# Another order for the opening of a causal attention stage: first key and query ahead, key rotated by VectorE, later sequences prepared in the first groups

**Trace summary.** One profiled execution on the slowest core, in us unless ns is written; L12 is line 12 of the kernel. 1 busy time (PEld: TensorE's weight loads), 2 busy tenths in 40 slices (PEclk: granted clock), 3 DMA queues, 4 the chain that ended last, 5 costly groups with the idle time before them and its releaser, 6 DMA issues. The chain is left out here.

```text
span 1282.8 us, 28258 instructions
## 1 busy us (share of the span) xinstructions
PE 954.0 (74%) x10886; PEld 744.1 (58%) x10886; DVE 984.6 (77%) x2194; ACT 674.2 (53%) x1281; POOL 754.2 (59%) x406
## 2 busy tenths in 40 slices
PE   3555221499996579999899999998999630299997
PEld 1221120398896236666666667666767530199996
DVE  5598778578886448888988888888888668578876
ACT  2786220143341357777777878777877440044342
POOL 0364200444430499999999999999999000254450
PEclk9898555599999579999999999999999855599999
DMA  8000020111110139999999999999999720011111
GB/s 310 1 0 1 1 70 0 28 31 32 28 28 2 49 69 180 178 176 175 170 181 181 174 163 175 177 173 173 176 175 169 125 71 0 18 34 47 33 49 34
DMA packets 319524, 123.72 MB, mean 96 GB/s; under 512 B 292640, under 2 KB 310048, under 8 KB 319136
## 3 DMA queue, kind: packets, MB, share of 16 engines
q1 hardware_dynamic: 315296, 112.99, 48.8%
q0 software_dynamic: 4096, 8.92, 3.0%
HBM read 18.84 MB, written 6.55 MB: 20 GB/s over the span
## 5 line engine op out<-in xcount | busy, mean ns | idle before, releaser
L906 POOL DMA_INDIRECT xg<-xn,idx x128 | 142.8, 1116 | 260.4 <-DVE y_lo L1028 115.0
L1254 PE MATMUL psO<-v_hi,pT_hi 128*128 128x128 f16 x1152 | 202.5, 220 | 17.5 <-DMA pT_lo<-p_lo 14.6
L1262 DVE TENSOR_REDUCE nmax<-psS 128x1 f32<-128x1024 f32 (+7 forms) x256 | 182.3, 748 | 27.4 <-PE psS L1205 27.4
L1254 PE MATMUL psO<-v_hi,pT_lo 128*128 128x128 f16 x1152 | 202.4, 220 | 0.0
L1254 PE MATMUL psO<-v_lo,pT_hi 128*128 128x128 f16 x1152 | 202.3, 220 | 0.0
L1307 ACT ACTIVATE psS<-psS,nmax 128x1024 f32<-128x1024 f32 (+7 forms) x256 | 184.2, 723 | 12.7 <-DVE nmax L1262 12.6
L1270 DVE TENSOR_TENSOR p_lo<-psS,p_hi 128x1024 f16<-128x1024 f32 x144 | 173.3, 1203 | 0.1
L1315 ACT ACTIVATE p_hi<-psS 128x1024 f16<-128x1024 f32 x144 | 147.2, 1022 | 4.9 <-DMA pT_lo<-p_lo 4.3
L1203 PE MATMUL psS<-qk_hi,qk_hi 128*128 128x512 f16 (+3 forms) x384 | 126.0, 328 | 31.1 <-POOL qk_lo L1481 20.2
L1472 POOL TENSOR_TENSOR turned<-straight,cos 128x1024 f32<-128x1024 f32 x48 | 113.0, 2354 | 54.9 <-ACT straight L1324 54.9
L1254 PEld LDWEIGHTS psO<-v_hi,pT_hi 128*128 128x128 f16 x1152 | 113.3, 98 | 33.2 <-DMA pT_lo<-p_lo 22.6
(11 more groups left out here) (230 smaller groups left out, 2885.9 us busy)
## 6 DMA issues: line engine op xcount, KB each, us to landing
swapped<-straight SPq DMA_DIRECT2D x96, 256.0 KB, 4.3
xn<-xs SPq DMA_DIRECT2D x8, 544.0 KB, 5.6
w_raw<-in_w SPq DMA_DIRECT2D x2, 2048.0 KB, 10.5
pT_lo<-p_lo SPq DMA_TRANSPOSE x144, 3.5
x<-in_x SPq DMA_DIRECT2D x4, 512.0 KB, 5.2
xg<-xn,idx POOLq DMA_INDIRECT x128, 2.7
pT_hi<-p_hi SPq DMA_TRANSPOSE x128, 3.7
out<-x SPq DMA_DIRECT2D x4, 512.0 KB, 3.2
```

What stands on the lines that cost most here:

```text
L906: pool.indirect_dma_start(xg[n % XB][:, c, :], None, xn_dram, bass.IndirectOffsetOnAxis(ap=idx[:, c, n:n + 1], axis=0)).then_inc(s_xg[n % ...
L1254: last = pe.matmul(psO[:, z * P:(z + 1) * P], p[:, at + i, :], v[r][:, i, cols], start=(i == 0 and m == 0), stop=(i == q and m == 2))
L1262: last = nc.vector.reduce_max(nmax[:, u, z:z + 1], bank_of(u)[:, columns(at, q)], AX_X, negate=True)
```

**Starting point.**

| what | before |
|---|---|
| time, median of 3 runs | 1289.44 us (1282.68 to 1290.98) |
| the profiled execution's own time, and its span | 1284.61 us, 1282.8 us |
| busy in the span: PE, DVE, ACT, POOL | 954.0, 984.6, 674.2, 754.2 us |
| busy in 500 to 600 us: PE, DVE, ACT, POOL | 91.99, 83.68, 76.81, 98.67 us |
| busy in 800 to 900 us: PE, DVE, ACT, POOL | 89.95, 83.99, 75.15, 98.59 us |
| granted TensorE clock, 420 to 440, 440 to 460, 460 to 490, 500 to 600 us | 0.50, 0.59, 0.90, 1.00 |

**Reference program.**

```python
def _L0_attn_b_ref(hidden_states, Wq, Wk, Wv, Wo):
    B, T, HID = (16, 64, 128)
    NH, NKV, D = (8, 4, 128)
    b, t, _ = hidden_states.shape          # 4, 1024
    q = (hidden_states @ Wq).reshape(b, t, NH, D).transpose(0, 2, 1, 3)
    k = (hidden_states @ Wk).reshape(b, t, NKV, D).transpose(0, 2, 1, 3)
    v = (hidden_states @ Wv).reshape(b, t, NKV, D).transpose(0, 2, 1, 3)
    ...
    q = q * cos + _rotate_half(q) * sin
    k = k * cos + _rotate_half(k) * sin
    k = jnp.repeat(k, groups, axis=1)
    v = jnp.repeat(v, groups, axis=1)
    attn = jnp.einsum('bhtd,bhsd->bhts', q, k) * scale
    attn = jnp.where(causal, -jnp.inf, attn)
    attn = jax.nn.softmax(attn, axis=-1)
    out = jnp.einsum('bhts,bhsd->bhtd', attn, v)
    out = out.transpose(0, 2, 1, 3).reshape(b, t, NH * D)
    return out @ Wo

x = x + _L0_attn_a_ref(_layernorm(x, axis=-1), ...)
x = x + _L0_ffn_ref(_layernorm(x, axis=-1), ...)
x = x + _L0_attn_b_ref(_layernorm(x, axis=-1), ...)
x = x + _L0_ffn_ref(_layernorm(x, axis=-1), ...)
```

**Patch.** The first sequence is normalised alone and turned in score bank 0; its first key and first query are projected whole into banks 1 and 2 and copied whole. VectorE rotates that key. GpSimd begins with the first query, in two halves. The product of value and output weights comes after them, and ScalarE's square root ahead of all its other work. The first three units of scores alternate with the value halves and the next group's key. Sequences 1 to 3 are normalised by ScalarE in the first three groups, split there, and turned by DMA transposes.

```diff
-    halves = [(0, i, h) for i in range(PROJ) for h in range(2)] + [(1, 0, 0), (1, 0, 1)] + ...
+    OPENED = GROUP
+    halves = [(0, i, h) for i in range(OPENED, PROJ) for h in range(2)] + [(1, 0, 0), (1, 0, 1)] + ...
...
+        def rows_at(u):
+            b, k = (u - 2) // PER + 1, (u - 2) % PER
+            return (b, k) if 0 < b < B else (0, 0)
...
             def _(pe):
+                need(pe, s_xs, T)
+                for t in range(T):
+                    last = pe.transpose(psS[0][:, t * P:(t + 1) * P], xs[:, t, :], w["ident"][:])
+                last.then_inc(s_xT, 1)
+                need(pe, s_xlo, 1)
+                for i, key in ((0, "wk"), (1, "wq")):
+                    hi, lo = net.hi[key][:, 0:P], net.lo[key][:, 0:P]
+                    for c in range(0, S, 512):
+                        for m, (wt, src) in enumerate(((hi, xT_hi), (hi, xT_lo), (lo, xT_hi))):
+                            last = pe.matmul(psS[1 + i][:, c:c + 512], wt, src[:, c:c + 512], start=(m == 0), stop=(m == 2))
+                    last.then_inc(s_opened, 1)
+                need(pe, s_raw, 2)
                 for h in range(NH):
                     last = pe.matmul(psS[1][:, h * P:(h + 1) * P], w["wvT"][:, h // GROUP * P:(h // GROUP + 1) * P],
                                      w["wo"][:, h * P:(h + 1) * P], start=True, stop=True)
                 last.then_inc(s_m, 1)
-                for b in range(B):
-                    pe.wait_ge(s_xs, ONE + (b + 1) * T)
...
-                for u in range(SLOTS):
-                    pe_scores(pe, u)
+                first_value = 2 * (ROT - OPENED)
+                for n, i, h in halves[:first_value]:
                     pe_proj(pe, n, i, h)
+                pe_scores(pe, 0)
+                for n, i, h in halves[first_value:first_value + 2]:
+                    pe_proj(pe, n, i, h)
+                pe_scores(pe, 1)
+                for n, i, h in halves[first_value + 2:first_value + 6]:
+                    pe_proj(pe, n, i, h)
+                pe_scores(pe, 2)
                 pe_flip(pe, 0)
...
             def _(dve):
+                hi, lo, from_cos, from_sin = qk_hi[0][0], qk_lo[0][0], turned[0], swapped[0]
+                need(dve, s_raw, 2)
+                nc.vector.tensor_tensor(from_cos[:], straight[0][:], w["cos"][:], ALU.mult).then_inc(s_key, 1)
+                need(dve, s_swap[0], 32)
+                nc.vector.tensor_tensor(from_sin[:], from_sin[:], w["sin"][:], ALU.mult).then_inc(s_key, 1)
...
+                nc.vector.tensor_tensor(lo[:], from_cos[:], hi[:], ALU.subtract).then_inc(s_keyed, 1)
+                need(dve, s_mhi, 1)
                 nc.vector.scalar_tensor_tensor(m_lo[:], psS[1][:], WM, m_hi[:], ALU.mult, ALU.subtract).then_inc(s_mlo, 1)
...
             def _(act):
-                act.wait_ge(s_m, ONE + 1)
+                need(act, s_var, 1)
+                nc.scalar.activation(work[:, 2, :], work[:, 2, :], ACT.Sqrt).then_inc(s_std, 1)
+                need(act, s_xT, 1)
+                nc.scalar.activation(xT_hi[:, 0:S], psS[0][:], ACT.Copy).then_inc(s_xhi, 1)
+                for i in range(OPENED):
+                    need(act, s_opened, i + 1)
+                    nc.scalar.activation(straight[i][:], psS[1 + i][:], ACT.Copy).then_inc(s_raw, 2)
+                need(act, s_m, 1)
                 nc.scalar.activation(m_hi[:], psS[1][:], ACT.Copy, scale=WM).then_inc(s_mhi, 1)
...
                 act_exp(act, 0)
                 act_high(act, 0)
+                for n, i, h in halves[first_value:first_value + 2]:
+                    act_proj(act, n, i, h)
+                act_exp(act, 1)
+                act_high(act, 1)
+                for n, i, h in halves[first_value + 2:first_value + 6]:
+                    act_proj(act, n, i, h)
                 act_flip(act, 0)
...
+                    b, k = rows_at(u)
+                    if b and k < 4:
+                        rows_normal(b, (2 * k, 2 * k + 1))
+                    if b and k == 4:
+                        rows_high(b)
...
             def _(sp):
                 for i in range(ROT):
                     swap(0, i)
+                turn(0)
                 swap(1, 0)
...
+                    if b and k == 6:
+                        turn_rows(b)
...
             def _(pool):
-                for p in range(NG * ROT):
+                passes = [(1, slice(S // 2, S)), (1, slice(0, S // 2))] + [(p, slice(0, S)) for p in range(2, NG * ROT)]
+                for k, (p, cols) in enumerate(passes):
```

More of the change, by code:

```diff
@@ L1113, in flipped @@
         return sum(on_pe(v) for v in range(u))
-    halves = [(0, i, h) for i in range(PROJ) for h in range(2)] + [(1, 0, 0), (1, 0, 1)] + [("T", v, 0) for v in range(1) if on_pe(v)]
+    OPENED = GROUP
+    halves = [(0, i, h) for i in range(OPENED, PROJ) for h in range(2)] + [(1, 0, 0), (1, 0, 1)] + [("T", v, 0) for v in range(1) if on_pe(v)]
     halves += plan(0)
@@ L1126, in attention_b @@
         mean, rstd = sb("mean", [P, NT]), sb("rstd", [P, NT])
-        xs = [sb(f"xs{i}", [P, S]) for i in range(2)]
+        shift = sb("shift", [P, NT])
+        xs, xr = sb("xs", [P, T, P]), sb("xr", [P, T, P])
+        xr_hi, xr_lo = sb("xr_hi", [P, S], F16), sb("xr_lo", [P, S], F16)
         xT_hi, xT_lo = sb("xT_hi", [P, B * S], F16), sb("xT_lo", [P, B * S], F16)
@@ L1143, in attention_b @@
         s_var, s_std, s_dve = sem("var"), sem("std"), sem("dve")
-        s_xs, s_xT, s_xhi, s_xlo = sem("xs"), sem("xT"), sem("x_hi"), sem("x_lo")
+        s_shift, s_xs, s_xT, s_xhi, s_xlo, s_opened = sem("shift"), sem("xs"), sem("xT"), sem("x_hi"), sem("x_lo"), sem("first_projected")
         s_m, s_mhi, s_mlo = sem("m"), sem("m_hi"), sem("m_lo")
         s_in, s_raw, s_swap = sem("projected"), sem("straight"), [sem(f"swapped{i}") for i in range(2)]
-        s_pool, s_rot = sem("pool"), sem("rotated")
+        s_pool, s_rot, s_key, s_keyed = sem("pool"), sem("rotated"), sem("first_key"), sem("first_key_rotated")
+        s_xr, s_rhi, s_rlo, s_rows = sem("rows_normalised"), sem("rows_high"), sem("rows_low"), [sem(f"rows_turned{b}") for b in range(B)]
         s_vhi, s_vlo = sem("v_hi"), sem("v_lo")
@@ L1158, in need, with rotation, x_turned @@
                 eng.wait_ge(s, ONE + n)
+        def rotation(eng, p, k):
+            if p == 0:
+                need(eng, s_key, k)
+            elif p > 0:
+                need(eng, s_pool, 4 * p + k)
+        def x_turned(eng, b):
+            if b == 0:
+                need(eng, s_xlo, 1)
+            else:
+                need(eng, s_rows[b], 32)
+        def rows_at(u):
+            b, k = (u - 2) // PER + 1, (u - 2) % PER
+            return (b, k) if 0 < b < B else (0, 0)
         def bank_of(u):
@@ L1196, in pe_scores @@
             need(pe, s_lo, u - SLOTS + 1)
-            need(pe, s_rot, n * ROT + 2 + PIECES[u % PER][-1][0])
+            need(pe, s_rot, n * ROT + 2 + PIECES[u % PER][-1][0] if u else 1)
+            need(pe, s_keyed, 1)
             for g, q, at in PIECES[u % PER]:
@@ L1210, in pe_proj @@
             half_taken(pe, turn_of[n, i, h] - 1)
-            need(pe, s_xlo, b + 1)
+            x_turned(pe, b)
             if i < ROT:
@@ L1322, in act_proj @@
                 need(act, s_swap[p % 2], 32 * (p // 2))
-                need(act, s_pool, 4 * (p - 2) + 1)
+                rotation(act, p - 2, 1)
                 nc.scalar.activation(straight[p % 2][:, h * 512:(h + 1) * 512], psP[:], ACT.Copy).then_inc(s_raw, 1)
@@ L1337, in _ @@
                 last.then_inc(s_m, 1)
-                for b in range(B):
-                    pe.wait_ge(s_xs, ONE + (b + 1) * T)
[L1341 to L1348, removed]
-                    pe_proj(pe, n, i, h)
-                need(pe, s_xlo, B)
-                for u in range(SLOTS):
-                    pe_scores(pe, u)
+                first_value = 2 * (ROT - OPENED)
+                for n, i, h in halves[:first_value]:
+                    pe_proj(pe, n, i, h)
+                pe_scores(pe, 0)
[5 more added lines that the diff above has]
+                pe_scores(pe, 2)
                 pe_flip(pe, 0)
@@ L1371, in _ @@
                 norm_stats(nc, dve, done, var, std, net.stats, work, mean[:], rstd[:])
[L1373 to L1380, removed]
@@ L1381, in _ @@
-                dve.wait_ge(s_mhi, ONE + 1)
-                nc.vector.scalar_tensor_tensor(m_lo[:], psS[1][:], WM, m_hi[:], ALU.mult, ALU.subtract).then_inc(s_mlo, 1)
[L1383 to L1389, removed]
@@ L1390, in _ @@
-                for k in range(4):
-                    dve_v_low(dve, 0, ROT + k // 2, k % 2)
+                for t in range(T):
+                    nc.vector.tensor_scalar(xs[:, t, :], net.x[:, t, :], mean[:, t:t + 1], rstd[:, t:t + 1],
+                                            op0=ALU.subtract, op1=ALU.mult).then_inc(s_xs, 1)
+                nc.vector.scalar_tensor_tensor(shift[:], mean[:], -1.0, rstd[:], ALU.mult, ALU.mult).then_inc(s_shift, 1)
```

(83 more changed lines are left out.)

**Effect.** The edit cost 0.87% of the run time.

| what | before | after |
|---|---|---|
| time, median of 4 runs | 1288.39 us (1282.68 to 1290.98) | 1298.28 us (1298.07 to 1300.53) |
| ratio to the kernel before | | 1.0087, 95% interval 1.005 to 1.0123 |
| profiled execution: own time, span | 1284.61, 1282.8 us | 1300.53, 1298.6 us |

The account below looks back on a forecast made before the run. The prediction took GpSimd's rotations to pace the attention: of some 13 us gained in the opening, 4 to 5 us would remain and be carried to the end, with added work fitting into slack, giving 1284 us, range 1273 to 1292.

Parts of the forecast that it names:

- GpSimd sets the pace in the kernel before: Attention from 433 us: GpSimd rotates 48 keys and queries one after the other, busy 98.6% of 500 to 900 us.
- the opening would gain 4 to 5 us: Second group's key: GpSimd's multiplication by the sine starts near 467 to 468 us instead of 472.12.
- the 13 that its parts promise: Opening: one rotation fewer and GpSimd's first pass near 430 us, so the second query is rotated some 13 us sooner.
- a table load of 1.28 us: Opening, ScalarE: between variance at 415.02 and square root at 416.3 us, which would start some 3.6 us sooner.
- this gain would be carried to the end: Whole attention: the 4 to 5 us that remain of the opening's gain also shorten the kernel's end.
- the added normalising on ScalarE and the turning by DMA fit into the slack of the first groups: First groups: preparing the later sequences there was claimed to fit into existing slack; no size of its own given.
- The way to slower that the prediction named: First three groups: added transposes and casts hold up swaps and probability tiles, GpSimd starves; 1295 us, chance of slower 0.05.
- a pause is made up later, since TensorE has slack: Attention: TensorE waits for GpSimd 11 times in 460 us, 18.9 us together, and has that slack to catch up.

**Why the prediction was wrong.**

The main cause of the slower time is the turning of sequences 1 to 3 by DMA: six transposes on SyncE's queue in three groups. Without them alone the changed kernel took 1285.43 us, against 1285.18 for the kernel before (ratio 1.0006, 0.9987 to 1.0026); with them the ratio was 1.0087. The difference is about 10 us, on average 3.5 for each pair.

- That GpSimd sets the pace in the kernel before, with one rotation after the other, was right: its rotations follow each other every 11.52 to 11.59 us from 447 us on, but for three of 12.43.
- That the opening would gain 4 to 5 us and not the 13 that its parts promise, because the second group's key is projected behind scores and values, was right in mechanism. From the stage's first operation on, the sine of that key came at 54.7 us instead of 58.3, 3.6 sooner, and GpSimd had waited 8.6 us for it. The square root started 0.03 us after the variance was ready, where it had waited 4.9 us before; the prediction had put a table load of 1.28 us between them, which ran ahead of the variance instead.
- That this gain would be carried to the end is not borne out. With the whole preparation of sequences 1 to 3 left out, GpSimd's last rotation came 3.0 us sooner after the stage's first operation, but the time was level with the kernel before (ratio 0.9992, 0.9974 to 1.0011). Of the 3.0 us, 0.64 had gone ahead of that operation.
- The step that failed: "the added normalising on ScalarE and the turning by DMA fit into the slack of the first groups". For ScalarE it held: with its normalising taken out of the groups the ratio stayed at 1.0089. For the DMAs it had been argued from engines alone, with no row of SyncE's queue read. That queue issued 17 transposes and three swaps per group, nearly without a gap where one group passes into the next (499.73 to 512.80 us in the kernel before); there two transposes of rows, 1.31 us of issuing each, came in. The key's swap was issued at 504.85 us, where ScalarE had copied the key by 502.43, and the multiplication by the sine waited 2.29 us; the next two groups the same, 2.40 and 2.42. In the kernel before, the swap of each of these keys was issued 0.03 us after the copy.
- The way to slower that the prediction named, added transposes and casts that hold up swaps and probability tiles (1295 us), is what came, by the transposes; it had been given too small a chance, 0.05.
- That the swap only has to go first was a wrong guess after the result: with that order alone the ratio was 1.0084. TensorE then waited 17.4 us for turned probabilities in 500 to 960 us, against 14.7, and the next two keys were copied late, so that GpSimd waited 2.60 and 2.59 us for them. The queue is not full as a whole, it was issuing for 87% of 500 to 950 us in the kernel before; but at this place something urgent stood behind the pair in either order.
- That a pause is made up later, since TensorE has slack, held only in part. From the sixth group on the changed kernel was about back at GpSimd's pace, which makes up nothing, and GpSimd waited another 6.8 us for four keys between 620 and 943 us. The swaps of these four were issued 0.03 us after ScalarE's copies: not their place in the queue was late, but the copies. With the second group's key projected ahead of the first values as well as the preparation left out, the second group opened 5.7 us sooner than with the preparation left out alone, and GpSimd then waited 6.1 us for six keys, against 0.4 for one; the ratios were 0.998 and 0.9992, with intervals that overlap. So keys come late without any row transpose too, and take back what an earlier opening gives; what makes them late is not shown.
- A smaller loss that was not foreseen: VectorE's subtraction for the rows' low part reads two tiles of SBUF, and each time a GpSimd addition ran 0.86 us longer, 2.6 us in three groups. This and 2.1 us of late waits are where the opening's 3.6 us went in the kernel without row transposes, by its trace; that kernel ends level with the one before.

The Trainium skill, Perfetto Trace Analysis, "What 'DMA-bound' means", has as one of its three cases an issuing engine whose own track is solid with DMA slices. The trace agrees for the place where the rows came in, not for the whole stage: SyncE's slices follow one another from 499.73 to 512.80 us in the kernel before.

What stays open: whether a pair delays the turned probabilities by its issuing (2.6 us) or by its packets in the DMA engines, which no run parted (their packets' time was 1.04 of the 16 engines' time in 500 to 900 us of the kernel before); for the three keys it was the place in the queue, as the two halves of their swaps landed 3.2 to 4.4 us after their issue, 3.2 to 4.5 in the kernel before. Open too are where in a group the queue would have had room, and the later waits. These came after stretches in which TensorE's granted clock had dropped, in the changed kernel

```profile
600.00:610.00 10.00, 6.28 (x47) 0.74 1.07 196
...
680.00:690.00 10.00, 10.00 (x89) 0.84 0.48 107
...
820.00:830.00 10.00, 10.00 (x86) 0.84 0.54 120
...
910.00:920.00 10.00, 7.15 (x39) 0.66 0.65 124
```

(stretch and its length in us, busy us and number of matmuls, granted clock, DMA share, GB/s; every such stretch of the kernel before from 470 to 1010 us has 1.00). TensorE had stood still for 2.25, 2.11, 2.31 and 3.68 us just before; the kernel before has a pause of 2.61 us at 1.00. Two more drops, 0.83 in 490 to 500 us and 0.90 and 0.93 in 880 to 900, had no such wait behind them. The kernel with the key ahead and the preparation left out had seven drops between 555 and 988 us (means of 0.76 to 0.80 over 6 to 7 us each) and still took 1281.02 us, against 1284.87 for the kernel before on the same chip: such drops need not make the kernel slower than that one. That the clock caused the later waits was not isolated.

**What to carry to other kernels.**

Work moved "into the background" needs room on every queue it uses, and the queue that issues DMAs is one of them: read its timeline at the place of insertion, as one reads an engine's, before counting a transfer as free. Where a queue runs without a gap, changing the order of what stands in it can move the delay to the next waiter, as it did here. And an opening that starts its pacing engine sooner gains only what the next input of that engine allows, and only as far as the limit behind it.

**What the runs showed of the hardware.**

Where VectorE ran an operation that reads two tiles of SBUF beside GpSimd's additions and multiplications, the two took turns. In the changed kernel, VectorE

```profile
533.40 2.85 DVE L1412 TENSOR_TENSOR xr_lo<-xr,xr_hi 128x1024 f16<-128x1024 f32 x1
```

and GpSimd

```profile
532.82 2.36 POOL L1555 TENSOR_TENSOR swapped<-swapped,sin 128x1024 f32<-128x1024 f32 x1
535.25 3.21 POOL L1559 TENSOR_TENSOR qk_hi<-turned,swapped 128x1024 f16<-128x1024 f32 x1
538.43 2.34 POOL L1560 TENSOR_TENSOR turned<-turned,swapped 128x1024 f32<-128x1024 f32 x1
```

The subtraction is drawn from 533.40, lasts until the running multiplication is over at 535.18 and then for one more us; the addition that starts at 535.25 takes 3.21 instead of 2.35 us. With these subtractions left out, the three additions that they had drawn out were back at 2.35 us. The Trainium skill, SBUF — State Buffer, "SBUF: two separate sides", tells of this as an exclusive lock on a shared pair of ports, held for the whole instruction, for VectorE operations with two SBUF inputs; the rows above agree.
